# Where the first cross attention gets its layer-norm statistics, its weights and its first keys and values

**Profile.** How to read it: one execution, slowest core, us unless ns; L and a number is a source line. 1 busy time by engine, 2 the same in 40 slices (tenths; PEclk the granted TensorE clock), 3 DMA queues, 4 the chain that set the end, 5 groups by cost and what they waited for, 6 DMA issues and landing times. The chain is left out here.

```text
span 1503.6 us, 31340 instructions
## 1 busy us (share of the span) xinstructions
PE 1193.3 (79%) x11216; PEld 922.6 (61%) x11216; DVE 1018.5 (68%) x2319; ACT 907.6 (60%) x1718; POOL 793.1 (53%) x630
## 2 busy tenths in 40 slices
PE   6898898989873888888199990899957998828992
PEld 2667666766663466666189990466644666627991
DVE  5999999999996657878401114577635899743444
ACT  3988988898871577765055552577734766504443
POOL 1998898898873214466635551111001256664662
PEclk8999999999996978978599995799987999958996
DMA  5212211321202020011457756100023011146885
GB/s 197 87 71 73 96 77 57 114 87 57 86 1 57 14 48 23 27 39 33 165 176 227 228 162 205 31 16 12 14 46 91 10 32 33 49 135 186 249 247 171
DMA packets 98156, 140.08 MB, mean 93 GB/s; under 512 B 13709, under 2 KB 77242, under 8 KB 93716
## 3 DMA queue, kind: packets, MB, share of 16 engines
q1 hardware_dynamic: 84404, 118.25, 25.9%
q0 software_dynamic: 9088, 17.07, 3.3%
q10 hardware_dynamic: 4512, 2.77, 0.6%
HBM read 107.52 MB, written 28.16 MB: 90 GB/s over the span
## 5 line engine op out<-in xcount | busy, mean ns | idle before, releaser
L328 POOL TENSOR_TENSOR M_dbx<-M_u,M_b_sb 128x1024 f32<-128x1024 f32 x127 | 297.3, 2365 | 41.4 <-DVE M_e L408 16.4
L424 DVE TENSOR_TENSOR_SCAN M_h<-M_pA,M_dbx 128x512 f32<-128x512 f32 x256 | 297.5, 1201 | 3.4 <-ACT M_pA L581 3.2
L581 ACT ACTIVATE M_pA<-M_dt,M_a_neg 128x504 f32<-128x504 f32 x256 | 175.1, 684 | 33.2 <-DVE M_h L424 28.3
L2460 PE MATMUL X_bank<-F_xT,F_wbuf 128*128 128x256 f32 x624 | 151.2, 386 | 0.0
L2098 POOL DMA_INDIRECT F_slots<-F_line,F_pos x128 | 127.5, 996 | 37.8 <-issue 37.2
L591 ACT ACTIVATE M_hc<-M_pT,M_cT 128x256 f32<-128x256 f32 x256 | 119.7, 469 | 33.3 <-PE M_pT L728 31.3
L744 PE MATMUL M_pY<-M_ident,M_hc 128*128 128x128 f32 x1024 | 136.7, 277 | 0.0
L1678 ACT ACTIVATE X_pt_sb<-X_bank 128x512 f32<-128x512 f32 x128 | 76.4, 597 | 93.8 <-PE X_bank L1810 93.7
L744 PEld LDWEIGHTS M_pY<-M_ident,M_hc 128*128 128x128 f32 x1024 | 126.6, 194 | 0.4
L1499 DVE TENSOR_REDUCE X_smax<-X_bank 128x8 f32<-128x512 f32 x128 | 82.2, 683 | 60.5 <-PE X_bank L1801 60.2
L2460 PEld LDWEIGHTS X_bank<-F_xT,F_wbuf 128*128 128x128 f32 x624 | 114.6, 194 | 13.4 <-ACT F_xT L2420 0.6
(11 more groups left out here) (336 smaller groups left out, 2752.2 us busy)
## 6 DMA issues: line engine op xcount, KB each, us to landing
M_b_sb<-M_rows_bc SPq DMA_DIRECT2D x32, 1024.0 KB, 4.8
F_wbuf<-in_F_wcat SPq DMA_DIRECT2D x39, 578.0 KB, 3.9
F_wbuf<-in_F_wcat SPq DMA_DIRECT2D x39, 450.0 KB, 4.2
X_s_sb<-F_slots SPq DMA_DIRECT2D x39, 132.0 KB, 3.4
F_xblk<-F_slots SPq DMA_DIRECT2D x39, 132.0 KB, 3.5
F_line<-F_line SPq DMA_DIRECT2D x16, 256.0 KB, 2.7
X_kT<-F_answers SPq DMA_DIRECT2D x8, 512.0 KB, 5.6
X_kv<-in_ctxT SPq DMA_DIRECT2D x2, 1344.0 KB, 9.8
```

Of the source, the lines that this page charges most:

```text
L328: pool.tensor_tensor(dbx[:, k % DBXS, :, :], u[:, g % 2, :, :], bc(b_sb[:, n, :], 1, 2), ALU.mult).then_inc(dbx_ready, 1)
L424: v.tensor_tensor_scan(h[:, k % STATES, half, :], pA[:, (2 * k + half) % DECAYS, :, :].rearrange("p b t -> p (b t)"), dbx[:, k % DBXS, hal ...
L581: act.activation(pA[:, (2 * k + half) % DECAYS, :, 1:SEQ], dt[:, g % 2, half, :].rearrange("p (b t) -> p b t", t=SEQ)[:, :, 1:SEQ], ACT.Ex ...
L2460: ins = pe.matmul(bank[:, H0 + 2 * (j % 2) + b, c % 2 * BLOCK:(c % 2 + 1) * BLOCK], wbuf[:, j % WBUFS, c * P:(c + 1) * P], xT[:, j % 2, :] ...
```

**Old kernel.**

| what | value |
|---|---|
| median of 3 runs | 1503.13 us (1495.77 to 1505.28) |
| profiled execution, its own time | 1505.65 us |
| its span | 1503.6 us |
| busy: PE, DVE, ACT, POOL | 79%, 68%, 60%, 53% |
| 460 to 484 us: PE busy 5.85 of 24.00 us | granted clock 0.60 |
| 484 to 504 us: PE busy 16.76 of 20.00 us | granted clock 0.80 |
| 504 to 520 us: PE busy 13.34 of 16.00 us | granted clock 0.89 |
| four transposes of L1867, first group / sixth group | 1.08 us / 0.60 us |
| starts of L1867, sixth, seventh and eighth group | 499.62, 501.78, 503.94 us |
| products of the last two q (L1883): start, length | 505.23, 1.88 us |
| copy of the last q (L1719): start, length | 507.15, 0.69 us |

**Computes.**

```python
x = x + mamba(layernorm(x))                       # state-space sublayer
x = x + xattn(layernorm(x), ctx_768, Wq, bq, ...) # first cross attention, 16 heads
x = x + moe(layernorm(x))                         # 8 experts, top 2, gelu
x = x + self_attention(layernorm(x))
x = x + xattn2(layernorm(x), ctx_768)
x = x + moe2(layernorm(x))

def xattn(query, key_value, Wq, bq, Wk, bk, Wv, bv, Wo, bo):
    q, k, v = query @ Wq + bq, key_value @ Wk + bk, key_value @ Wv + bv   # then split in 16 heads of 8
    attn = jnp.einsum('bhqd,bhkd->bhqk', q, k) * scale
    attn = jax.nn.softmax(jnp.clip(attn, -CLAMP, CLAMP), axis=-1)
    attn = jnp.where(jnp.any(jnp.isnan(attn)), 1.0 / Nkv, attn)
    return jnp.einsum('bhqk,bhkd->bqhd', attn, v) @ Wo + bo
```

**Patch.** The state-space block gets three more jobs. Its SyncE queue loads the weights, the biases and the context of the cross attention behind group 1's rows. At its end, ahead of the last residual, VectorE takes the statistics of groups 0 to 6 in two pieces, and GpSimd the power for groups 0 to 3. In the next block VectorE takes the statistics of group 7 only and normalises the first four groups without a wait for GpSimd, which makes the power for groups 4 to 7 meanwhile. k and V of group 0 are projected and copied inside the loop over the groups; ahead of the scores TensorE now waits for all copies of q.

```diff
@@ -122,6 +122,22 @@
     link(v.scalar_tensor_tensor(ln.dm2[:, :], ln.diff[:, :], 0.25, ln.diff[:, :], ALU.mult, ALU.mult))
 
 
+def group_stats(v, link, ln, x, lo, hi):
+
+    at = slice(lo * TILES, hi * TILES)
+    for n in range(lo * TILES, hi * TILES):
+        ins = v.bn_stats(ln.stats[:, n, :], x[:, n, :])
+    link(ins)
+    mean_a, mean_b = ln.stats[:, at, 1], ln.stats[:, at, 4]
+    v.tensor_tensor(ln.sum[:, at], mean_a, mean_b, ALU.add)
+    v.tensor_tensor(ln.diff[:, at], mean_a, mean_b, ALU.subtract)
+    link(v.tensor_tensor(ln.m2[:, at], ln.stats[:, at, 2], ln.stats[:, at, 5], ALU.add))
+    v.tensor_scalar(ln.mean[:, at], ln.sum[:, at], 0.5, None, ALU.mult)
+    v.tensor_scalar(ln.m2[:, at], ln.m2[:, at], 1.0 / D, LN_EPS, ALU.mult, ALU.add)
+    link(v.scalar_tensor_tensor(ln.dm2[:, at], ln.diff[:, at], 0.25, ln.diff[:, at], ALU.mult, ALU.mult))
+    return v.tensor_tensor(ln.var_eps[:, at], ln.m2[:, at], ln.dm2[:, at], ALU.add)
+
+
 def layer_norm_apply(v, x, ln, xn):
 
     for t in range(TILES):
...
@@ -278,6 +295,9 @@
                 send_rows(g)
                 for i in range(CHUNKS):
                     load_b(g, i)
+                if g == 1:
+                    early.load(sp, early_in)
+            sp.wait_ge(early_in, 16 * early.loads)
 
         @block.gpsimd
         def _(pool):
@@ -346,6 +366,12 @@
                 if n == 15 and c + 1 < GROUPS:
                     make_u(c + 1)
             gate(GROUPS - 1)
+            first = slice(0, early.POWERS * TILES)
+            pool.memset(early.ln.minus_half[:, :], -0.5).then_inc(consts, 1)
+            pool.wait_ge(consts, 4)
+            pool.wait_ge(next_var, 1)
+            pool.tensor_tensor(early.ln.rstd[:, first], early.ln.var_eps[:, first], early.ln.minus_half[:, first],
+                               ALU.pow).then_inc(next_rstd, 1)
 
         @block.vector
         def _(v):
@@ -504,6 +530,9 @@
                         make_dt(c + 1)
             skip_first(GROUPS - 1)
             skip_last(GROUPS - 1)
+            v.wait_ge(o_done, GROUPS - 1)
+            group_stats(v, link, early.ln, x, 0, early.POWERS).then_inc(next_var, 1)
+            group_stats(v, link, early.ln, x, early.POWERS, early.STATS).then_inc(next_var, 1)
             residual(GROUPS - 1)
 
         @block.scalar
@@ -1333,7 +1362,32 @@
     return 0 <= g < GROUPS
 
 
-def attention_stage(nc, m, pre, w, x, bank, ident, ctxT=None, guarded=False):
+class EarlyInputs:
+
+
+    STATS, POWERS = GROUPS - 1, 4
+
+    def __init__(self, m, pre, w, ctxT):
+        self.ln = LayerNorm(m, LANES)
+        self.kv = m.sb("kv", [DC, TOKENS])
+        self.ctxT = ctxT
+        self.bo_row, self.bo = w[pre + "_bo"], m.sb("bo", [P, D])
+        sizes = (("wq", [D, P]), ("wk", [DC, P]), ("wv", [DC, 2, HALF]), ("wo", [P, D]), ("bq", [P, 1]), ("bk", [P, 1]),
+                 ("bv_col", [P, 1]), ("wv_all", [DC, P]))
+        self.buf = {k: m.sb(k, shape) for k, shape in sizes}
+        self.src = {k: w[f"{pre}_{k}"] for k, shape in sizes}
+        for k, shape in (("mask", [P, 4]), ("ident", [P, P])):
+            self.buf[k], self.src[k] = m.sb(k, shape), w[k]
+        self.loads = len(self.buf) + 2
+
+    def load(self, eng, sem):
+        for k in self.buf:
+            eng.dma_start(everything(self.buf[k]), self.src[k]).then_inc(sem, 16)
+        eng.dma_start(self.bo[:, :], self.bo_row.partition_broadcast(P)).then_inc(sem, 16)
+        eng.dma_start(self.kv[:, :], self.ctxT).then_inc(sem, 16)
+
+
+def attention_stage(nc, m, pre, w, x, bank, ident, ctxT=None, guarded=False, early=None):
 
 
 
@@ -1343,23 +1397,28 @@
     C = D if self_attn else DC
     SCALE = float(HD) ** -0.5
     st = Stage()
-    wq = m.sb("wq", [D, P])
-    wk = m.sb("wk", [C, P])
-    wv = m.sb("wv", [C, 2, HALF])
-    wo = m.sb("wo", [P, D])
-    bq = m.sb("bq", [P, 1])
-    bk = m.sb("bk", [P, 1])
-    bv_col = m.sb("bv_col", [P, 1])
-    bo = m.sb("bo", [P, D])
+    if guarded:
+        wq, wk, wv, wo, bq, bk, bv_col, mask, wv_all = (early.buf[k] for k in (
+            "wq", "wk", "wv", "wo", "bq", "bk", "bv_col", "mask", "wv_all"))
+        bo = early.bo
+    else:
+        wq = m.sb("wq", [D, P])
+        wk = m.sb("wk", [C, P])
+        wv = m.sb("wv", [C, 2, HALF])
+        wo = m.sb("wo", [P, D])
+        bq = m.sb("bq", [P, 1])
+        bk = m.sb("bk", [P, 1])
+        bv_col = m.sb("bv_col", [P, 1])
+        bo = m.sb("bo", [P, D])
+        mask = m.sb("mask", [P, 4])
     bq_scaled = m.sb("bq_scaled", [P, 1])
     bk_masked = m.sb("bk_masked", [P, 4])
-    mask = m.sb("mask", [P, 4])
     bv_cols = m.sb("bv_cols", [P, P])
     bias = m.sb("bias", [P, D])
-    kv = None if self_attn else m.sb("kv", [C, TOKENS])
+    kv = early.kv if guarded else None if self_attn else m.sb("kv", [C, TOKENS])
     QS = GROUPS if guarded else 2
     CLAMP = 10000.0
-    ln = LayerNorm(m, LANES if guarded else TILES)
+    ln = early.ln if guarded else LayerNorm(m)
     xn = None if guarded else m.sb("xn", [P, TILES, D])
     xnT = None if guarded else m.sb("xnT", [D, GROUP])
     qT = m.sb("qT", [P, QS, GROUP])
...
@@ -1446,17 +1502,16 @@
     st.sync_other_rows = sync_other_rows
 
     def pool_start_guarded(pool):
-        pool.memset(ln.minus_half[:, :], -0.5).then_inc(consts, 1)
+        late = slice(early.POWERS * TILES, LANES)
+        pool.wait_ge(var_ready, 1)
+        pool.tensor_tensor(ln.rstd[:, late], ln.var_eps[:, late], ln.minus_half[:, late], ALU.pow).then_inc(rstd_ready, 1)
         pool.memset(nan_sum[:, :], 0.0).then_inc(consts, 1)
         pool.memset(ones[:, :], 1.0).then_inc(consts, 1)
-        pool.wait_ge(consts, 3)
-        pool.wait_ge(var_ready, 1)
-        pool.tensor_tensor(ln.rstd[:, :], ln.var_eps[:, :], ln.minus_half[:, :], ALU.pow).then_inc(rstd_ready, 1)
         pool.memset(everything(vd), 0.0).then_inc(consts, 1)
         for hl in range(2):
-            pool.wait_ge(consts, 4 + hl)
+            pool.wait_ge(consts, 3 + hl)
             pool.memset(vd[hl * HALF:(hl + 1) * HALF, :, :, :, hl, HD:COLS], 1.0).then_inc(consts, 1)
-        pool.wait_ge(consts, 6)
+        pool.wait_ge(consts, 5)
 
     st.pool_start_guarded = pool_start_guarded
 
@@ -1564,29 +1619,25 @@
     st.vector_start = vector_start
 
     def small_constants(v):
-        v.wait_ge(w_in, 16 * NW)
+        if not guarded:
+            v.wait_ge(w_in, 16 * NW)
         v.tensor_scalar(bq_scaled[:, :], bq[:, :], SCALE, None, ALU.mult)
         v.tensor_copy(bv_cols[:, :], bc(bv_col[:, 0], 1, P))
         v.tensor_scalar(bk_masked[:, :], mask[:, :], bk[:, 0:1], None, ALU.mult).then_inc(setup, 1)
 
     def vector_start_guarded(v, link):
 
-        for n in range(LANES):
-            ins = v.bn_stats(ln.stats[:, n, :], x[:, n, :])
-        link(ins)
-        layer_norm_moments(v, link, ln)
-        v.tensor_tensor(ln.var_eps[:, :], ln.m2[:, :], ln.dm2[:, :], ALU.add).then_inc(var_ready, 1)
+        group_stats(v, link, ln, x, early.STATS, GROUPS).then_inc(var_ready, 1)
         small_constants(v)
-        v.wait_ge(rstd_ready, 1)
         for g in range(GROUPS):
+            if g == early.POWERS:
+                v.wait_ge(rstd_ready, 1)
             reach(v, xT_psum, g - 1)
             for t in range(TILES):
                 n = g * TILES + t
                 ins = v.tensor_scalar(on[:, g % 2, t, :], x[:, n, :], ln.mean[:, n:n + 1], ln.rstd[:, n:n + 1],
                                       ALU.subtract, ALU.mult)
             ins.then_inc(xn_ready, 1)
-        v.wait_ge(kv_first, 16)
-        v.wait_ge(kv_rest, 16)
         link(v.tensor_reduce(kv_mean[:, :], kv[:, :].rearrange("c (b k) -> c b k", k=SEQ), AX.X, ALU.add))
         v.tensor_scalar(kv_mean[:, :], kv_mean[:, :], 1.0 / SEQ, None, ALU.mult).then_inc(mean_ready, 1)
         v.wait_ge(bias_psum, 1)
@@ -1702,9 +1753,7 @@
     st.scalar_first = scalar_first
 
     def scalar_first_guarded(act):
-        act.wait_ge(w_in, 16 * NW)
         act.wait_ge(setup, 1)
-        act.wait_ge(consts, 6)
 
         def turned(g):
             act.wait_ge(xT_psum, g + 1)
@@ -1718,9 +1767,11 @@
                 act.wait_ge(q_psum, g)
                 act.activation(qT[:, g - 1, :], bank[:, 2 + (g - 1) % 2, :], ACT.Identity, bias=bq_scaled[:, 0:1],
                                scale=SCALE).then_inc(q_ready, 1)
-        copy_k(act, 0, 0)
-        copy_k(act, 0, 1)
-        copy_v(act, 0)
+            if g in (2, 3):
+                copy_k(act, 0, g - 2)
+            if g == 6:
+                act.wait_ge(consts, 5)
+                copy_v(act, 0)
 
     st.scalar_first_guarded = scalar_first_guarded
 
@@ -1770,7 +1821,8 @@
         if self_attn:
             pe.wait_ge(xnT_ready, g + 1)
         else:
-            pe.wait_ge(kv_first if g == 0 else kv_rest, 16)
+            if not guarded:
+                pe.wait_ge(kv_first if g == 0 else kv_rest, 16)
         reach(pe, y_done, g - 2)
         reach(pe, v_ready, g)
```

(38 more changed lines are left out.)

**Predicted.** The prediction took the kernel between the two layers as a serial chain bound by waits, not by an engine's load. Its terms, -12.6 + 1.0 - 0.8 = -12.4 us, gave 1490.7 us, range 1484 to 1499.

**Outcome.** Faster: a run takes 0.99% less time than it did.

Over 14 runs of each kernel the changed one took 1489.04 us (1481.14 to 1498.84) and the one before 1504.87 us (1495.77 to 1510.4). The ratio is 0.9901, with a 95% interval of 0.988 to 0.9922: 14.9 us less, between 11.7 and 18.1.

The account below looks back on a forecast made before the run.

Parts of the forecast that it names:

- sum of its chain: From the last residual to the first scores: -12.6 + 1.0 - 0.8 = -12.4 us.
- The main cause: Between the state-space block's last residual and TensorE's loop: start 4.3 us behind the residual, not 16.9, saving 12.6 us.
- The price in the old block: Ahead of the last residual: 7.3 us of early VectorE work in 6.29 us idle, residual about 1.0 us later.
- Behind the loop: From the last q to the scores: copies of k go under the loop, gain 0.8 us.
- The loop at the lower clock: TensorE's earlier loop at the lower clock throughout: eight groups 14 us more, time 1505 us; no separate chance given.
- What follows should only shift: Everything after the first scores: the same pipeline, only shifted, so 1490.7 us.

**Why the prediction was right.**

The forecast was 1490.7 us, and 1489.04 us was measured. The sum of its chain was good; a gain of the clock was not in it. That the two times lie so near is in part luck: the forecast took its 12.4 us off 1503.13 us, a median of three runs, and over 14 runs the kernel before took 1504.87. The measured gain was 14.9 us.

- **The main cause.** A serial chain between two layers became shorter. Between the end of the last residual of the state-space layer and TensorE's first transposes stood a barrier, statistics of 32 tiles (6.29 us) and one power on GpSimd (5.50 us), 16.93 us in all. Afterwards it is 4.30 us. The forecast said 12.6 us saved there; the trace shows 12.63. The whole gain at the first scores is 13.1 us in one profile and 12.1 in another, and it arrives at the end in full: in the kernel before and the second profile of the changed one, everything behind the first scores took the same 991.7 us at the same mean clock of 0.87, and the spans differ by 12.1 us. With the early statistics, powers and loads alone, and k and V still behind the loop, the kernel took 1487.91 us beside 1504.57 us before, so this part is enough for the gain.
- **The price in the old block.** The residual was to start 1.0 us later, since 28 tiles need 7.3 us in an idle time of 6.29. It started at 470.90 in place of 469.62; 0.3 of these 1.3 us were there before the new work began.
- **Behind the loop.** The forecast gave 0.8 us for k and V under the loop. With that part alone in the kernel before, the way from the residual to the first scores went from 42.32 to 41.47 us, so 0.85. In the whole change the loop and its tail took 22.9 us in one execution and 24.4 in another, in place of 24.7: the second ran its first groups longer at the lower level.
- **The loop at the lower clock.** The forecast named it as the way to 1505 us: a loop that starts earlier might run at the lower level throughout. It did not. The lower level ended 3.3 us into the loop in one execution and 6.2 us in the other (4.9 us in the kernel before), and the groups then took 2.16 us as before.
- **"What follows should only shift": the step that failed.** It holds at equal clock, and the clock is not equal. The spans of the first pair of profiles differ by 24.3 us, 9.1 of them between the first scores and the first residual of the attention, 49.9 us against 40.8 at a granted clock of 0.76 against 1.00. In a second profile of the same changed kernel that stage took 48.3 us at 0.79. How long TensorE spends at the lower level (0.50 of full speed) differs from execution to execution. By a straight line through 76 executions of all kernels each us of it goes with 0.34 us of time. On average the changed kernel spent 17.4 us less there than the one before (282.2 against 299.6). Some 12 of these lie in the shortened wait, where nothing runs, and the rest is worth about 2 us. By this estimate the mean gain of 15.0 us is 13.1 of chain (+- 1.4) and 1.9 of clock. The forecast of 12.4 had the clock at nothing.

The clock is also why parts of the change do not add up. In the kernel before, TensorE waits 2.7 us for the copies of k behind the loop, and its clock falls to 0.50 some 2 us after it resumes. With three useless matmuls in that wait it took 1495.18 us in place of 1504.57, though its first scores came only 0.5 us earlier. And with statistics and power put back behind the barrier, the rest of the change kept, it took 1491.2 us, and the whole change beside it 1492.32, though its first scores came at 509.4: 10 us later. So in the time the early statistics and power hardly show on top of the rest (over all executions the means are 1492.1 and 1489.3). In two profiles with the same clock behind the first scores (0.89) they do: the changed kernel's first scores come 10.6 us earlier and its end 10.5.

The two kernels lose differently to the clock. Around the wait between residual and loop lies one stretch at the lower level, 27.3 us with statistics and power put back, 13.6 and 17.1 in the two profiles of the whole change. Outside it the kernel with statistics and power put back spent 247.6 us at the lower level (274.9 less 27.3) and the whole change 266.8 (282.2 less 15.4, the mean of its two profiles). By the same estimate 19.2 us at 0.34 are 6.5 us, which pay for about half of its longer chain. That chain is some 12 us longer, when the 1.9 us are left out by which its profile was ahead at the residual already. The mean times differ by 2.8 us, so some 3 us stay unexplained. The Trainium skill ("TensorE: Matmul & The Clock Gate", section "What's actually happening") says that the clock gate follows the engine's recent activity by a clock of its own that does not start with the kernel, and that its transitions therefore differ between runs. The two profiles of the one changed kernel, 1.00 and 0.79 in the same stage, agree with that.

What stays open is which placement of TensorE's gaps keeps the clock up most often. Outside that stretch around the wait the kernel before spent 272.3 us at the lower level and the changed one 266.8, and each of the five variants less, 245.5 to 258.1; no run here shows why.

**What to carry to other kernels.**

Look for the chain between two layers, not for a busy engine: statistics, a small power and the loads can move into an idle time of the layer before. All of them must, since with either the loads or the statistics and power left behind the barrier the first scores came 9 to 10 us later again. Compare two profiles only after looking at the granted clock of each stage, and take a second profile of the same kernel before a stage's difference is put down to the change. Where TensorE waits a few us in a stretch that is otherwise dense, it is worth a try to fill the wait, as one run here did with nothing but useless matmuls.

**What the hardware showed that was not expected.**

- GpSimd's power does not hold VectorE up here, and its memset does. While the power of 16 columns ran (474.55 to 477.45), VectorE normalised eight tiles in 2.13 us. One tile, issued about when GpSimd's memsets began, took 2.81 us in place of 0.34, to 480.1, where the 2.02 us memset ended. In the kernel before, the first tile took 2.01 us beside the same memset. The Trainium skill ("SBUF — State Buffer", section "Who interferes with whom") says that a VectorE instruction in a mode with two ports, which such a tensor_scalar can enter, contends with GpSimd, and that whoever issues first holds the shared ports for the whole instruction. The memset agrees with it; the power does not, and the measurement decides.
- The power's time rises with its columns: 1.04 us for 4, 2.93 for 16, 4.16 for 24, 5.50 for 32.
- One program spends different times at the lower clock: the 18 executions of the changed kernel had mean granted clocks of 0.898 to 0.912, and took 1498.84 to 1481.14 us.
